# First stage of a two-layer adaLN network: the scans of four batches as one written-out sequence of 64 steps

**Profiler page.** One profiled execution on the slowest core, in us unless ns is written; L12 is line 12 of the kernel. 1 busy time (PEld: TensorE's weight loads), 2 busy tenths in 40 slices (PEclk: granted clock), 3 DMA queues, 4 the chain that ended last, 5 costly groups with the idle time before them and its releaser, 6 DMA issues. The chain is left out here.

```text
span 2698.4 us, 85247 instructions
## 1 busy us (share of the span) xinstructions
PE 2424.1 (90%) x33716; PEld 1377.3 (51%) x33716; DVE 1894.4 (70%) x4210; ACT 1551.2 (57%) x3738; POOL 1133.2 (42%) x1296
## 2 busy tenths in 40 slices
PE   6786785999999999999999999999999996799988
PEld 3232232656666666666666666666666663233323
DVE  3654655877888778777888878877878882456553
ACT  3232232767677777777766777777776673234433
POOL 0110113655555555555555555555555550122220
PEclk9887887999999999999999999999999997799988
DMA  1000002222322223222322222222222220100000
GB/s 61 0 0 0 0 0 68 59 48 51 81 56 54 54 63 71 51 59 49 82 53 57 53 70 63 57 55 56 71 54 56 55 50 11 30 1 0 5 4 8
DMA packets 200538, 115.95 MB, mean 43 GB/s; under 512 B 31904, under 2 KB 191392, under 8 KB 199904
## 3 DMA queue, kind: packets, MB, share of 16 engines
q1 hardware_dynamic: 200160, 110.66, 17.3%
HBM read 23.42 MB, written 1.05 MB: 9 GB/s over the span
## 5 line engine op out<-in xcount | busy, mean ns | idle before, releaser
L1159 POOL TENSOR_TENSOR qka<-qkc,qks 128x512 f32<-128x512 f32 x384 | 487.4, 1269 | 486.4 <-DVE qks L1212 485.3
L1166 POOL TENSOR_TENSOR qkr<-qka,rnc 128x512 f32<-128x512 f32 x384 | 412.1, 1073 | 57.5 <-POOL rnc L1163 1.0
L857 PE MATMUL PS<-wqkv,xst 128*128 128x512 f32 x768 | 395.8, 597 | 19.0 <-DMA xst<-X 17.2
L1069 ACT ACTIVATE oT<-PS 128x256 f32<-128x256 f32 x384 | 147.8, 385 | 367.6 <-PE PS L952 367.6
L1205 DVE TENSOR_TENSOR qkc<-PS,rc 128x512 f32<-128x512 f32 x384 | 263.1, 685 | 119.9 <-ACT qksq L1036 116.2
L1212 DVE TENSOR_TENSOR qks<-PS,rs 128x256 f32<-128x256 f32 x768 | 285.6, 413 | 0.0
L878 PEld LDWEIGHTS PS<-vv,pT 64*32 64x32 f32 x9216 | 128.8, 106 | 307.1 <-issue 304.1
L1218 DVE TENSOR_REDUCE ssr<-qksq 128x8 f32<-128x512 f32 x384 | 258.8, 674 | 0.0
L891 PE MATMUL PS<-ident,qkr 128*128 128x128 f32 x1536 | 251.9, 286 | 1.8 <-DVE qks L1212 1.8
L1042 ACT ACTIVATE qkT<-PS 128x512 f32<-128x512 f32 x384 | 228.0, 594 | 20.0 <-PE PS L891 19.3
L1036 ACT ACTIVATE qksq<-PS 128x512 f32<-128x512 f32 x384 | 222.9, 580 | 12.8 <-PE PS L857 12.6
(11 more groups left out here) (255 smaller groups left out, 4783.0 us busy)
## 6 DMA issues: line engine op xcount, KB each, us to landing
vv<-vrow SPq DMA_DIRECT2D x768, 65.0 KB, 2.1
vv<-vrow SPq DMA_DIRECT2D x576, 32.5 KB, 1.9
wqkv<-in_wqkv SPq DMA_DIRECT2D x24, 384.0 KB, 3.7
xst<-X SPq DMA_DIRECT2D x192, 32.0 KB, 1.9
fx<-XA SPq DMA_DIRECT2D x48, 128.0 KB, 2.7
vv<-vrow SPq DMA_DIRECT2D x192, 16.2 KB, 1.8
wog<-in_wo SPq DMA_DIRECT2D x24, 128.0 KB, 2.6
w<-in_w SPq DMA_DIRECT2D x6, 341.0 KB, 3.1
```

Source lines behind the costliest of these rows:

```text
L857: pe.matmul(PS[:, BQK[u % 2], :], xst[:, tile, :], wqkv[:, g, 0:2 * GW], start=True, stop=True).then_inc(qk_mm, 1)
L1159: pool.tensor_tensor(qka[:, slot], qkc[:, slot], qks[:, slot], ALU.add).then_inc(add_done, 1)
L1166: pool.tensor_tensor(qkr[:, slot].rearrange("p a h d -> p (a h) d"), qka[:, slot].rearrange("p a h d -> p (a h) d"), rnc[:, slot].unsqueez ...
```

**Old kernel.**

| what | value |
|---|---|
| time before, median of 3 | 2690.94 us (2690.35 to 2693.26) |
| profiled execution, its own time | 2700.15 us, span 2698.4 us |
| first stage, from the first layer norm of VectorE to the last one's exponential on ScalarE | 20.5 to 436.0 us of the span |
| busy between 67 and 135 us (one pass of the loop is about 103 us) | PE 47.58, DVE 43.03, ACT 17.13, POOL 11.46 of 68.00 us |
| granted TensorE clock between 67 and 135 us, and between 450 and 520 us | 0.85, 0.96 |
| VectorE decay subtractions L503, 67 to 420 us, by 512, 384, 256, 128 tokens | 746, 612, 480, 347 ns mean |
| VectorE products L492, 67 to 420 us, by the same, two heads | 1221, 944, 688, 412 ns mean |
| ScalarE copies from PSUM of 512 tokens (L370); ScalarE exponential of 256 from PSUM in the second stage (L1069) | 597; 385 ns mean |
| TensorE matmuls of the second stage on 64-row, 32-column tiles (L928, 128 rows of the array hold two such tiles) | 12288 of 222 ns mean, 190.1 us busy together |

**Task.**

```python
DIM, STATE, HEADS, HEAD_DIM, INNER, KERNEL = 128, 64, 8, 32, 256, 4
x = input_tensor @ Wx.T            # input: the modulated layer norm of the batch
z = input_tensor @ Wz.T
x = _silu(_causal_conv(x, conv_w, conv_b))
b = (x @ Wb.T).reshape(bsz, seq, HEADS, STATE)
c = (x @ Wc.T).reshape(bsz, seq, HEADS, STATE)
dt = jax.nn.softplus(x @ Wdt.T + b_dt)
a = -jnp.exp(log_a)
# scan over tokens: state = exp(dt*a) * state + (dt*b) x ; y = c . state
y = _ssd_scan(x.reshape(bsz, seq, HEADS, HEAD_DIM), b, c, dt, a)
y = y + d_param[None, None, :, None] * xh
yn = group_norm(y)                 # mean and variance over tokens and HEAD_DIM, per head
out = (yn.reshape(bsz, seq, INNER) * _silu(z)) @ Wout.T
```

**Change tried.** The loop over batches is gone. All 64 steps stand in one sequence, and in each step the engines also get fixed pieces of the two following batches' preparation and of the last one's ending. The state copies of `b` are no longer padded with zeros to 128 rows: the two heads of a pair are two 64-row products in different halves of the array. An output product is issued for four heads (two pairs) in a row, three steps later. The decay subtraction moves from VectorE into the bias of ScalarE's exponential, which is now one instruction for each head and block, off the diagonal and on it apart; the mask is added in PSUM by a bf16 product, after the decay sums have been computed a second time. VectorE keeps the product with the scores, and GpSimd multiplies a part of the layer norm. At the start the layer norms no longer wait for the modulation weights. Cut to its core:

```diff
-            with pe.Fori(0, B) as b:
...
-                        mm = pe.matmul(PS[:, 2 + 2 * (g % 2) + q, 0:L - i * P],
-                                       bz[:, q, m, i * P:(i + 1) * P], cpair[:, m, i * P:L],
-                                       start=True, stop=True)
...
-                        ins = v.tensor_scalar(dec[:, g % 2, q, 0:L - i * P], PS[:, q, i * P:L],
-                                              cols[:, 1, i, h:h + 1], 0.0, ALU.subtract, ALU.min)
...
-                    pool.tensor_tensor(dec[:, g % 2, :, 0:P], dec[:, g % 2, :, 0:P],
-                                       tri[:].unsqueeze(1).to_broadcast([P, 2, P]), ALU.mult).then_inc(dec_tri, 1)
...
+        AHEAD, LAG = 5, 3
+        SCAN = B * STEPS_A
+        END = SCAN + 12
+        BAB, BG, BY = 0, 2, 4
+        Z = (5, 6, 7)
...
+            def sums(pair, masked):
+                b, m = pair // PAIRS, pair % PAIRS
+                for q in range(2):
+                    r = QUAD * q
+                    mm = pe.matmul(PS[:, BAB + q, :], selh[r:r + SH, 2 * m + q, :], acum[r:r + SH, b % 2, :],
+                                   start=True, stop=not masked, tile_position=(r, 0))
+                return mm
+            def spread(pair):
+                pe.wait_ge(dt_steps, DT_OPS * (pair // PAIRS + 1))
+                if pair:
+                    pe.wait_ge(dec_ready, NT * pair)
+                else:
+                    pe.wait_ge(xpad_ready, 2 * FM)
+                sums(pair, False).then_inc(ab_mm, 1)
+            def mask(pair):
+                pe.wait_ge(off_ready, pair + 1)
+                if pair == 0:
+                    pe.wait_ge(tri_ready, 2)
+                sums(pair, True)
+                for q in range(2):
+                    mm = pe.matmul(PS[:, BAB + q, :], identb[:], trib[:].rearrange("p i n -> p (i n)"),
+                                   start=False, stop=True)
+                mm.then_inc(tri_mm, 1)
+            def scores(k):
+                b, g = part(k)
+                m, i = g // NT, g % NT
+                pe.wait_ge(bc_ready, max(BC * b + 2 * m + 2, 4))
+                if k:
+                    pe.wait_ge(w_ready, k)
+                for q in range(2):
+                    r = SN * q
+                    mm = pe.matmul(PS[:, BG + q, 0:L - i * P], bcT[r:r + SN, b % 2, 0, m, i * P:(i + 1) * P],
+                                   bcT[r:r + SN, b % 2, 1, m, i * P:L], start=True, stop=True, tile_position=(r, 0))
+                mm.then_inc(g_mm, 1)
+            def outputs(k):
+                b, g = part(k)
+                u, i = g // (2 * NT), g % NT
+                pe.wait_ge(w_ready, k + 1)
+                if i == 0:
+                    pe.wait_ge(xdt_ready, 2 * (b + 1))
+                    if u:
+                        pe.wait_ge(gn_steps, GN_OPS * b + 2)
+                    elif b:
+                        pe.wait_ge(xr_ready, b)
+                    else:
+                        pe.wait_ge(zs_ready, FM)
+                n = L - i * P
+                for e in range(4):
+                    r, h, q = SP * e, 4 * u + e, e % 2
+                    mm = pe.matmul(PS[r:r + SP, BY, i * P:L], xdt[:, b % 2, i, h * SP:(h + 1) * SP],
+                                   wgt[:, e // 2, AT[i] + q * n:AT[i] + (q + 1) * n],
+                                   start=(i == 0), stop=(i == NT - 1), tile_position=(0, r))
+                mm.then_inc(y_mm, 1)
+            def pieces(s, g):
+                f, e, d = s + 1, s + 2, s - 1
...
+                if g == 2 and f < B:
+                    pe.wait_ge(bc_ready, BC * s + 7)
+                    project_dt(f, Z[2])
+                if g == 3 and f < B:
+                    pe.wait_ge(zs_ready, FM * (f + 1))
+                    inputs_T(f, 0, Z[0])
+                    inputs_T(f, 1, Z[1])
+                if g == 4 and d >= 0:
+                    pe.wait_ge(gn_steps, GN_OPS * d + 12)
+                    pe.matmul(PS[:, BY, 0:2 * FM], grpm[:], gst[:].rearrange("p a b -> p (a b)"),
+                              start=True, stop=True).then_inc(gs_mm, 1)
+                if g == 5 and f < B:
+                    columns(f, Z[2])
+                if g == 6 and d >= 0:
+                    pe.wait_ge(gn_steps, GN_OPS * (d + 1))
+                    for m in range(FM):
+                        mm = pe.matmul(PS[:, BY, :], wout[:, m, :], zs[:, d, m, :], start=(m == 0), stop=(m == FM - 1))
+                    mm.then_inc(wout_mm, 1)
+                if g == 6 and s < B:
+                    if f < B:
+                        pe.wait_ge(cols_ready, 2 * (f + 1))
+                    else:
+                        pe.wait_ge(bc_ready, BC * s + 7)
+                    project_bc(s, 7, Z[2])
+                if g == 7 and d >= 0:
+                    if f < B:
+                        pe.wait_ge(xdt_ready, 2 * f + 1)
+                    mean(d, 1, Z[0])
+                if g == 8 and e < B:
+                    if d >= 0:
+                        pe.wait_ge(ln_cent, norm(d, 1) + 1)
+                    else:
+                        pe.wait_ge(xdt_ready, 2 * f + 1)
+                    mean(e, 0, Z[0])
+                if g == 9 and d >= 0:
+                    if f < B:
+                        pe.wait_ge(xdt_ready, 2 * f + 2)
+                    var(d, 1, Z[1])
+                if g == 10 and e < B:
+                    pe.wait_ge(bc_ready, BC * s + 8)
+                    var(e, 0, Z[2])
+                if g == 10 and f < B:
+                    pe.wait_ge(ln_cent, norm(e, 0) + 1 if e < B else norm(d, 1) + 1)
+                    project_bc(f, 0, Z[0])
+                if g == 11 and f < B:
+                    if d >= 0:
+                        pe.wait_ge(ln_vr, 3 * norm(d, 1) + 1)
+                    else:
+                        pe.wait_ge(xdt_ready, 2 * f + 2)
+                    project_bc(f, 1, Z[1])
+                if g == 12 and e < B:
+                    pe.wait_ge(bc_ready, BC * f + 2)
+                    project(e, 0, Z[0:2])
+                if g == 13 and f < B:
+                    if e < B:
+                        pe.wait_ge(ln_vr, 3 * norm(e, 0) + 1)
+                    else:
+                        pe.wait_ge(bc_ready, BC * s + 8)
+                    project_bc(f, 2, Z[2])
+                if g == 14 and f < B:
+                    if e < B:
+                        pe.wait_ge(xpad_ready, FM * (e + 1))
+                    else:
+                        pe.wait_ge(bc_ready, BC * f + 2)
+                    project_bc(f, 3, Z[0])
+                    project_bc(f, 4, Z[1])
+                if g == 15 and f < B:
+                    pe.wait_ge(bc_ready, BC * f + 3)
+                    project_bc(f, 5, Z[2])
...
+            def step(k):
+                pair, n = (k + AHEAD) // NT, (k + AHEAD) % NT
+                if n == 0 and pair < SCAN // NT:
+                    spread(pair)
+                if n == 2 and pair < SCAN // NT:
+                    mask(pair)
+                if 0 <= k < SCAN:
+                    scores(k)
+                if 0 <= k - LAG < SCAN and (k - LAG) // NT % 2:
+                    outputs(k - LAG)
+                if k >= 0:
+                    pieces(*part(k))
+            pe.wait_ge(landed, 16 * len(FIRST))
+            mean(0, 0, 5)
+            mean(1, 0, 0)
+            modulation()
+            var(0, 0, 6)
+            var(1, 0, 1)
+            pe.wait_ge(weights, 16 * len(REST))
+            pe.wait_ge(mod_steps, MOD_OPS)
+            pe.wait_ge(ln_vr, 1)
+            project(0, 0, (5, 7))
+            project(0, 1, (6, 4))
+            pe.wait_ge(xpad_ready, 1)
+            project_dt(0, 5)
+            project_bc(0, 0, 2)
+            project_bc(0, 1, 3)
+            pe.wait_ge(xpad_ready, 2)
+            inputs_T(0, 0, 7)
+            pe.wait_ge(zs_ready, 2)
+            inputs_T(0, 1, 6)
+            project(1, 0, (0, 1))
+            columns(0, 5)
+            pe.wait_ge(bc_ready, 1)
+            project_bc(0, 2, 2)
+            pe.wait_ge(bc_ready, 2)
+            project_bc(0, 3, 3)
+            pe.wait_ge(xdt_ready, 2)
+            project_bc(0, 4, 6)
+            project_bc(0, 5, 7)
+            for k in range(-AHEAD, END):
+                step(k)
...
+            def decay(pair, i, diagonal):
+                b, m = pair // PAIRS, pair % PAIRS
+                n = L - i * P
+                if diagonal:
+                    act.wait_ge(tri_mm, pair + 1)
+                    lo, hi = 0, P
+                else:
+                    act.wait_ge(ab_mm, pair + 1)
+                    act.wait_ge(cols_ready, 2 * (b + 1))
+                    lo, hi = P, n
+                if pair >= 2:
+                    act.wait_ge(w_ready, NT * (pair - 2) + i + 1)
+                for q in range(2):
+                    h, at = 2 * m + q, AT[i] + q * n
+                    ins = act.activation(dec[:, pair % 2, at + lo:at + hi], PS[:, BAB + q, i * P + lo:i * P + hi],
```

(249 more changed lines are left out.)

545 lines of the change are left out of this document (219 added, 326 removed).

**Effect.** Faster: a run takes 3.5% less time than it did.

The changed kernel takes 2599.22 us (median of 4 runs, 2595.4 to 2604.89), the kernel before 2692.1 us beside it (2690.35 to 2698.08). The ratio is 0.9651, with a 95% interval of 0.9638 to 0.9665: 92.9 us faster. In the profiled executions the span goes from 2698.4 to 2599.4 us, 99.0 us less. VectorE's last write of the first stage ends at 346.3 us, where before it ended at 439.8 (start plus duration of that instruction in either trace): 93.5 of these 99.0 us lie in the first stage, and the rest of the program keeps its length to within a few us.

A forecast was written before the change was run, and what follows sets the result against it. The order of passes, no full engine, was taken to bound the first stage. Start near 50 us, steps about 240 and ending 22 end it near 312, 128 us less; with 123 us counted, 2568 us, range 2520 to 2630.

The forecast's parts named there:

- one batch's preparation and ending: First stage: 58 of a pass's 103.6 us, mostly engines waiting for each other, would run beside another batch's scan.
- 28 us of TensorE's work in a batch's steps: First stage's scan: decay sums, mask, scores and outputs take TensorE 28 us a batch instead of about 41, row halves overlapping.
- 57 us in a batch: TensorE's whole work per first-stage batch: 28 us in steps, 13.9 for b and c, some 15 for the rest.
- some 10 us: First-stage batch: added for uneven steps and for scores and weighing alternating on a single pair of banks.
- 66 us in a full batch: First stage: predicted time of a full batch, less in the first and last.
- the predicted 312: End of the first stage near 312 us, where the norm ended near 440 before: 128 us less.
- start near 50 us: First stage: the scan starts near 50 us, where it started at 58.53 before.
- instead of 240: First stage: the 64 steps of the scan take about 240 us together.
- instead of 22: First stage: the ending after the 64 steps takes 22 us.
- 5 aside: First-stage gain of 128 us lowered to 123 us, for waits that couldn't be seen.
- to keep about 40 us a batch and ScalarE to get about 35: First stage: VectorE loses 17.5 us of decay subtractions, keeping about 40 us; ScalarE gets about 35, many short exponentials.
- The slower end: First stage: fixed-order waits in every step, row halves not overlapping, over 110 us a batch, 2720 us; slower had chance 0.04.

**Why the prediction was right, and where its terms were off.**

**The cause of the gain.** The prediction held that one batch's preparation and ending, chains in which engines wait for each other, would disappear behind other batches' scans. That is what the runs show. With all operations of the changed kernel, but with each batch's preparation and ending behind its 16 steps instead of between them, the kernel took 2700.14 us, 1.0016 times the kernel before (1.0004 to 1.0029): the 92.9 us of gain hang on the interleaving. In the trace, TensorE's idle time fell from 28.3 us in a pass of 103.6 us to 3 or 4 us in a batch of 65 to 71 us, while its busy time went from 75.3 us to between 61.7 and 67.4. Over the whole stage, 63 of the 93.5 us that it became shorter are TensorE's idle time and 30 its busy time. The kernel without the interleaving pays for more than that idle time: it has the scan's start, 11 us, in every batch instead of once, some 33 us more, and TensorE's granted clock was 0.74 in the batch looked at. So its 101 us above the changed kernel are the worth of the order as a whole, with start and clock. That the interleaving alone, with the old steps, would give the same was not tried.

**Less work on TensorE.** The prediction counted 28 us of TensorE's work in a batch's steps instead of about 41, and 57 us in a batch, at the full clock. The overlap behind this number is real: two heads' scores on 512 tokens took 1.13 us instead of 1.88. But no gain of the half-height scores (64 rows for each head, in different halves of the array) shows. With the scores over all 128 rows again in the changed kernel (their values are then others, as each sums over two heads), TensorE's busy time for them was 19 us more in three batches, and the kernel took 2597.86 us against 2599.22. Alone in the kernel before the half-height scores gave 2697.05 us, 1.0012 times its time: there the steps are a round of four engines, and a pair looked at went only from 10.64 to 10.29 us.

**What took that gain back.** The step of the prediction that failed is "some 10 us" for uneven steps on top of 57 us, "66 us in a full batch": the sum was near (66.9, 70.6 and 65.1 us), its reason was wrong, and that it came near is luck. Waits took 3 to 4 us a batch. The rest was the clock: TensorE's granted clock in these batches was 0.83 to 0.87, with stretches at 1.2 GHz in which the same instruction takes nearly twice as long (the mask's product 1.03 instead of 0.60 us), though TensorE was 95% busy. The second batch, the only one with all pieces, shows the three terms: 3.1 us idle; at a granted clock of 0.85 an estimated 0.30 of its 70.6 us at half speed, of which half, 10 us, is lost; and the 57 us of work that were predicted. With full-height scores the granted clock was 0.95 to 0.96 at the same busy share. An added product that nothing needs in each step, an estimated 20 us of work, left the time at 2600.32 us and two, 34 us of work, made it 2605.63, with the clock at 0.95 or 0.96 in five of the six batches looked at. Added work without a higher clock did count: with the decay sums computed a third time, some 14 us of work, the kernel took 2613.84 us, and two batches at 0.86 and 0.83 (0.85 and 0.87 without the sums) grew by 4.0 and 6.2 us. What in the work makes the clock fall stays open; idle time doesn't tell, as its share was the same with either height of the scores.

The Trainium skill, on the page "TensorE: Matmul & The Clock Gate", section "What's actually happening", has the lower clock as the default, which activity releases. This trace agrees as far as the two levels go (granted clocks of 0.50 and 1.00 in neighbouring stretches); but busy time alone didn't keep the clock up here, with 0.85 over three batches that were 95% busy.

**The 31 us between the predicted 2568 us and the measured 2599.** The stage ended at 346 us instead of the predicted 312. The scan was to start near 50 us and its first scores started at 64.03: 14 us. The prediction counted the start from the scaling of the inputs, which did come at 46.54 us instead of 58.53. But the first pair's decays have no other work to hide behind, and 10.9 us pass from the first decay sums (53.10 us) to the first scores; the prediction had no term for that, and the first product with the scores came at 66.22 us, as before (66.80). The 64 steps took 256.7 us instead of 240, 17 us more. The lower clock alone is worth more than that: a granted clock of 0.85 over 202.6 us means the lower level in 0.30 of the time, 61 us, of which half is lost where TensorE is busy, an estimate of some 30 us. The ending took some 26 us instead of 22. Of these 34 us the prediction had set 5 aside, as 123 us of gain for a stage 128 us shorter.

**VectorE and ScalarE.** VectorE was said to keep about 40 us a batch and ScalarE to get about 35. They had at most 39 and 34 us of batches that took 65 to 71, and neither bounded them.

**The slower end.** It was said to need waits in fixed order in every step and row halves that don't overlap. Neither came: the products overlap, and waits are 3 to 4 us a batch.

**What to carry to other kernels.**

When no engine is full, look at which chain alone holds the time and give it other work to run beside; making single operations cheaper can be worth nothing, as the half-height scores were in both kernels. When TensorE then becomes the bound, read the granted clock of the stretch beside its busy share: a saving in array time is only real if the clock stays, and an experiment that adds work can show whether it does. A written-out pipeline also has a price at its start and end; count it as terms of the sum.

**What the runs showed of the hardware that was not expected.**

- TensorE at its lower clock while 95% busy: 0.83 to 0.87 granted with 64-row scores, 0.95 to 0.96 with 128-row scores in the same places, at the same kernel time.
- One added 128-row bf16 product per step (0.31 us each) moved the granted clock of two batches from 0.85 and 0.87 to 0.95; in the profiled execution the first batch stayed at 0.84. With two per step all three were at 0.95 or 0.96.
- The clock differs between executions of one kernel, and the time with it: with one added product per step, mean clocks of 0.954 and 0.957 went with 2606.26 and 2605.58 us, 0.960 and 0.961 with 2593.13 and 2595.06 us.
- Two products on 64 rows each, in different halves of the array, take 1.13 us for 512 tokens, where two on 128 rows take 1.88 us.
